# One-core DLRM tower: top-layer units gathered into every fourth step, rows begun eight steps ahead, weight pieces loaded in half lanes on ScalarE's queue, first lookups with places of their own

### Which function is being tuned?

```python
# ids (2048, 40), tables (rows, 32): 8 of the fields have tables of 1000 rows
e = jnp.stack([tbl_f[ids[:, f]] for f in range(40)], axis=1)      # (2048, 40, 32)
iidx, jidx = jnp.triu_indices(40, k=1)                            # 780 pairs
z = jnp.einsum('bpd,pde,bpe->bp', e[:, iidx], M, e[:, jidx])      # M (780, 32, 32)
h = jnp.concatenate([z, dense_ctx], axis=1)                       # (2048, 796)
h = jnp.maximum(h @ W_top1 + b_top1, 0.0)                         # 512
h = jnp.maximum(h @ W_top2 + b_top2, 0.0)                         # 256
y = h @ W_top3                                                    # (2048, 1)
```

### What was edited?

Seven things. (1) The top-layer units, dealt before as one or two in most steps, are dealt as 3 or 4 in each fourth step (3, 7, 11, ...). (2) Turns of blocks come at other, even steps, mostly eight or more ahead of the block's first use, and the last block meets its targets in the order 1, 2, 3, 0, 4 to 9. (3) The wait of SyncE for the store of y is moved a chunk later, and block 4's rows go ahead of the wait for z_last. (4) A piece of W is loaded for one half of the lanes only, by ScalarE's queue, in a ring of 8 with a lead of 6; head and tail change halves from piece to piece. (5) 10 pieces instead of 4 are cut before chunk 0's steps; the other 16 at every second step instead of 22 at every step. (6) The small tables come in two parts on ScalarE's queue. (7) The first eight lookups have hit arrays, index rows and banks of their own, so that none waits for another.

```diff
-GROUPS = [(n, m) for n in range(BLOCKS) for m in range(n + 1)]
+LAST_TARGETS = [1, 2, 3, 0, *range(HOT + 2, BLOCKS)]
+GROUPS = [(n, m) for n in range(BLOCKS) for m in (LAST_TARGETS if n + 1 == BLOCKS else range(n + 1))]
...
-RAW_RING = 4
+RAW_RING = 8
+RAW_LEAD = 6
...
-SPLIT_START = 4
+SPLIT_START = 10
 SPLIT_AFTER = [0] * NG
 for g in range(PIECES - SPLIT_START):
-    SPLIT_AFTER[g] = 1
+    SPLIT_AFTER[2 * g + 1] = 1
...
-TURN_STEP = {4: 3, 5: 7, 6: 12, 7: 19, 8: 27, 9: 36}
-FIRST_TURN_STEP = {3: 2, 4: 7, 5: 12, 6: 17, 7: 23, 8: 30, 9: 38}
-NEXT_TURN_STEP = {0: 40, 1: 49, 2: 51, 3: 53}
+TURN_STEP = {4: 2, 5: 6, 6: 12, 7: 20, 8: 28, 9: 36}
+FIRST_TURN_STEP = {3: 2, 4: 6, 5: 10, 6: 16, 7: 22, 8: 30, 9: 36}
+NEXT_TURN_STEP = {0: 38, 1: 48, 2: 50, 3: 54}
...
-LOOK_UP_STEP = {19: 0, 20: 1, 24: 2, 25: 3, 41: 4, 42: 5, 45: 6, 46: 7}
+LOOK_UP_STEP = {19: 0, 20: 1, 24: 2, 25: 3, 39: 4, 40: 5, 43: 6, 44: 7}
...
-MASK_AFTER = {21: 0, 26: 1, 43: 2, 46: 3}
+MASK_AFTER = {21: 0, 26: 1, 41: 2, 45: 3}
...
-MLP_PART = dealt(MLP_UNITS, [(step, 0 if step % 4 == 2 else 2 if step % 4 == 3 and step < 17 else 1) for step in range(3, 34)]
-                 + [(step, 1) for step in range(35, NG) if step % 4 in (0, 3)])
-LAST_PART = dealt(MLP_UNITS, [(step, 0 if step % 4 == 2 else 2) for step in range(3, 28)])
+MLP_PART = dealt(MLP_UNITS, zip(range(3, NG, 4), (4, 3, 4, 3, 4, 3, 4, 3, 4, 4, 0, 2)))
+LAST_PART = dealt(MLP_UNITS, zip(range(3, 28, 4), MLP_DEPTH))
...
-EARLY_PART = dealt(EARLY, [(step, 0 if step % 4 == 2 or step == 49 else 2 if step in (29, 33, 37, 41, 53) else 1)
-                           for step in range(OWN_FROM, NG - 1)])
+EARLY_PART = dealt(EARLY, [(step, H1T) for step in range(OWN_FROM + 3, NG, 4)])
...
+        half = [slice(s * (P // 2), (s + 1) * (P // 2)) for s in range(2)]
+        raw = [stage[half[s % 2], s // 2 * RAW:(s // 2 + 1) * RAW] for s in range(RAW_RING)]
...
+        oh_first = [S[:, 2 - f // 4 + f // 2 % 2, f % 2 * QT:(f % 2 + 1) * QT, :] for f in range(6)]
+        oh_first += [oh[:, f, :, :] for f in range(2)]
...
             def store_y(c):
                 sp.wait_ge(mlp_kept, (c + 1) * MLP_ITEMS)
                 sp.dma_start(t_out[c], y[:, :]).then_inc(y_out, FULL)
+
+            def free_y(c):
                 sp.wait_ge(y_out, (c + 1) * FULL)
                 sp.sem_inc(y_free, 1)
...
+            for n in range(HOT + 2):
+                load_s(0, n)
...
             for c in range(CHUNKS):
                 last = c + 1 == CHUNKS
                 if c > 0:
...
+                    load_s(c, 4)
                     sp.wait_ge(z_last, c)
                     load_dense(c)
-                    for n in range(HOT + 2, 7):
-                        load_s(c, n)
-                    if not last:
-                        load_qp(c + 1, 2)
+                    if c > 1:
+                        free_y(c - 2)
+                    load_s(c, 5)
+                    load_s(c, 6)
                 load_s(c, 7)
+                if c > 0 and not last:
+                    load_qp(c + 1, 2)
+                load_s(c, 8)
...
+            def load_piece(n):
+                s = n % RAW_RING
+                if n >= RAW_RING:
+                    act.wait_ge(weights_split, n - RAW_RING + 1)
+                act.dma_start(raw[s], t_m[half[s % 2], n * RAW:(n + 1) * RAW]).then_inc(raw_in[s], FULL)
...
             def split_heads(n):
                 s = n % RAW_RING
+                if RAW_RING <= n + RAW_LEAD < PIECES:
+                    load_piece(n + RAW_LEAD)
                 act.wait_ge(raw_in[s], (n // RAW_RING + 1) * FULL)
-                nc.scalar.activation(W[:, EMB + n * RAW:EMB + (n + 1) * RAW], raw[s], ACT.Copy).then_inc(heads_split, 1)
+                nc.scalar.activation(W[half[s % 2], EMB + n * RAW:EMB + (n + 1) * RAW], raw[s], ACT.Copy).then_inc(heads_split, 1)
...
             def split_tails(n):
                 part = slice(EMB + n * RAW, EMB + (n + 1) * RAW)
                 dve.wait_ge(heads_split, n + 1)
-                nc.vector.tensor_tensor(W[P // 2:P, part], raw[n % RAW_RING][P // 2:P, :], W[P // 2:P, part].bitcast(F32),
+                nc.vector.tensor_tensor(W[half[1 - n % 2], part], raw[n % RAW_RING], W[half[n % 2], part].bitcast(F32),
                                         ALU.subtract).then_inc(weights_split, 1)
```

More of the change, by code:

```diff
@@ L198, in build_tower @@
         w2 = stage[:, ZT * HID1:].rearrange("p (t h) -> p t h", t=H1T)
-        raw = [stage[:, s * RAW:(s + 1) * RAW] for s in range(RAW_RING)]
-        assert RAW_RING * RAW <= ZT * HID1 + H1T * HID2
+        half = [slice(s * (P // 2), (s + 1) * (P // 2)) for s in range(2)]
+        raw = [stage[half[s % 2], s // 2 * RAW:(s // 2 + 1) * RAW] for s in range(RAW_RING)]
+        assert RAW_RING // 2 * RAW <= ZT * HID1 + H1T * HID2
         hot_raw = z[:, 0:len(SMALL), :].rearrange("p f (t w) -> p f t w", t=QT)
@@ L205, in build_tower @@
         qp_half = h1[:, 3, 0:P].bitcast(F16).rearrange("p (w b) -> p w b", w=2)
+        oh_first = [S[:, 2 - f // 4 + f // 2 % 2, f % 2 * QT:(f % 2 + 1) * QT, :] for f in range(6)]
+        oh_first += [oh[:, f, :, :] for f in range(2)]
+        late_qp = X[:, X_SLOTS - 4:, :].rearrange("p s b -> p (s b)").bitcast(F16).rearrange("p (k w f b) -> p k w f b", k=2, w=2, f=2)
+        qp_first = [qp[:, k, :, :, :] for k in range(2)] + [late_qp[:, k, :, :, :] for k in range(2)]
         t_ps = ctx.enter_context(nc.psum_tensor("t_ps", [P, 2, PER, CHUNK], F32))
@@ L212, in build_tower @@
         mlp_ps = ctx.enter_context(nc.psum_tensor("mlp_ps", [P, 2 * CHUNK], F32))
+        first_banks = [hot_ps[:, :].rearrange("p (f b) -> p f b", f=2), mlp_ps[:, :].rearrange("p (f b) -> p f b", f=2),
+                       t_ps[:, 1, 0:2, :], t_ps[:, 1, 2:4, :]]
         hot_ids_in = sem("hot_ids_in")
@@ L217, in build_tower @@
         consts_in = sem("consts_in")
-        hot_in = sem("hot_in")
+        hot_in = [sem(f"hot_in{b}") for b in range(HOT)]
         mlp_in = sem("mlp_in")
@@ L221, in build_tower @@
         idx_in = [sem(f"idx_in{p}") for p in range(2)]
+        first_qp_in = [sem(f"first_qp_in{k}") for k in range(2 * HOT)]
         qp_in = [sem(f"qp_in{p}") for p in range(2)]
@@ L267, in load_ids, with load_top @@
                 sp.dma_start(idx[c % 2][:, :], t_ids[c]).then_inc(idx_in[c % 2], FULL)
[L269 to L273, removed]
+            def load_top():
+                sp.wait_ge(weights_split, PIECES)
+                sp.dma_start(w1, t_w1.rearrange("(t p) h -> p t h", p=P)).then_inc(mlp_in, FULL)
+                sp.dma_start(w2, t_w2.rearrange("(t p) h -> p t h", p=P)).then_inc(mlp_in, FULL)
             def load_dense(c):
@@ L312, in _ @@
                 sp.dma_start(t_qp[:, :, w].rearrange("c k f (h y) -> (c k) (f h y)", y=P), qp_half[:, w, :]).then_inc(qp_out, FULL)
+            sp.dma_start(picks[:, :], t_pick).then_inc(consts_in, FULL)
             sp.dma_start(ident[:, :], t_ident).then_inc(consts_in, FULL)
-            sp.dma_start(picks[:, :], t_pick).then_inc(consts_in, FULL)
-            load_piece(0)
             sp.wait_ge(qp_out, 2 * FULL)
[L317 to L329, removed]
+            for k in range(2 * HOT):
+                sp.dma_start(qp_first[k], t_qp[0, k].partition_broadcast(P)).then_inc(first_qp_in[k], FULL)
+            for n in range(HOT + 2):
+                load_s(0, n)
+                if n == 1:
+                    load_ids(1)
+                    load_dense(0)
             load_qp(1, 0)
             load_qp(1, 1)
[L332 to L345, removed]
+            for n in range(HOT + 2, 7):
+                load_s(0, n)
             load_qp(1, 2)
-            sp.wait_ge(weights_split, PIECES)
-            sp.dma_start(w1, t_w1.rearrange("(t p) h -> p t h", p=P)).then_inc(mlp_in, FULL)
-            sp.dma_start(w2, t_w2.rearrange("(t p) h -> p t h", p=P)).then_inc(mlp_in, FULL)
             for c in range(CHUNKS):
@@ L373, in _ @@
                     store_y(c - 1)
+            free_y(CHUNKS - 2)
             store_y(CHUNKS - 1)
@@ L422, in turn, with look_up @@
                 last.then_inc(turned, 1)
-            def look_up(c, f, bank, first=False):
+            def look_up(c, f, first=False):
                 k = f // 2
@@ L427, in look_up @@
                     pe.wait_ge(masked, mask_of(c, k))
-                elif f % 2 == 0 and k >= 2:
-                    pe.wait_ge(masked, k - 1)
                 pe.wait_ge(oh_built, look_up_of(c, f) + 1)
+                bank = first_banks[k if first else 0][:, f % 2, :]
+                hits = oh_first[f] if first else oh[:, f % OH_RING, :, :]
                 terms = [(t, part) for t in range(QT) for part in range(2)]
                 for t, part in terms:
-                    last = pe.matmul(bank[:, f % 2 * CHUNK:(f % 2 + 1) * CHUNK], T[:, f, t, part, :], oh[:, f % OH_RING, t, :],
+                    last = pe.matmul(bank, T[:, f, t, part, :], hits[:, t, :],
```

(84 more changed lines are left out.)

13 lines of the change are left out of this document (6 added, 7 removed).

### What did one profiled run look like?

The page is one execution under the profiler, slowest core; times in us unless marked ns, Lnnn a source line. Parts: engine busy times, 40 slices in busy tenths (PEclk is TensorE's granted clock), DMA queues, the critical chain, the costliest instruction groups (busy, mean ns, idle before and its releaser), DMA issues.

```text
span 814.9 us, 16564 instructions
## 1 busy us (share of the span) xinstructions
PE 683.0 (84%) x6160; PEld 469.8 (58%) x6160; DVE 587.6 (72%) x607; ACT 207.6 (25%) x460; POOL 494.8 (61%) x516
## 2 busy tenths in 40 slices
PE   2436656888999899988999899988999899999998
PEld 1324334556665576655666676656666566566665
DVE  3567875687788677776787677776778677776774
ACT  2224510312241132313241132314141132311101
POOL 6777633457774777377773777377764777475000
PEclk9997777999999999999999999999999999999999
DMA  7578663355333534354333533254434533353110
GB/s 209 167 224 253 206 197 85 88 139 150 95 104 105 156 80 110 82 160 121 105 106 97 162 76 107 77 169 110 118 93 123 148 88 111 86 160 92 40 39 1
DMA packets 87181, 98.58 MB, mean 121 GB/s; under 512 B 17464, under 2 KB 68416, under 8 KB 86976
## 3 DMA queue, kind: packets, MB, share of 16 engines
q1 hardware_dynamic: 70720, 89.09, 34.7%
q0 software_dynamic: 16384, 8.42, 7.4%
HBM read 76.40 MB, written 21.05 MB: 120 GB/s over the span
## 4 chain that ended last, share of the span: by engine, by line
PE 51%; DMA 20%; DVE 13%; issue 8%; SPq 7%; ACT 1%; DVEq 0%; ACTq 0%
PE t_ps L448 18%; PE z_ps L462 17%; DMA s_rows<-HL 11%; PE mlp_ps L482 8%; DVE prod L681 8%; SPq L296 6%; DMA S<-s_rows 4%; PE hot_ps L433 4%; DVE picked L671 2%; DMA stage<-in_m 2%; DVE W L651 2%; DMA out_y<-y 2%; SPq L281 1%; PE turn_ps L418 1%; PE mlp_ps L497 1%
## 5 line engine op out<-in xcount | busy, mean ns | idle before, releaser
L390 POOL DMA_INDIRECT E<-in_tbl,idx x512 | 494.6, 966 | 253.3 <-issue 153.8
L681 DVE TENSOR_TENSOR prod<-t_ps,X 128x1024 f32<-128x1024 f32 (+1 forms) x440 | 504.4, 1171 | 182.0 <-PE t_ps L448 108.8
L448 PE MATMUL t_ps<-S,W 128*128 128x256 f32 x1680 | 303.3, 310 | 100.6 <-DVE prod L681 37.4
L448 PEld LDWEIGHTS t_ps<-S,W 128*128 128x128 f32 x1680 | 233.3, 196 | 193.8 <-DVE prod L681 85.6
L462 PE MATMUL z_ps<-prod,picks 128*32 128x256 f32 x3360 | 223.5, 397 | 0.1
L462 PEld LDWEIGHTS z_ps<-prod,picks 128*32 128x32 f32 x3360 | 106.4, 112 | 88.2 <-issue 22.1
L482 PE MATMUL mlp_ps<-z,stage 128*128 128x256 f32 x392 | 112.7, 384 | 1.7 <-ACT h L590 1.1
L567 ACT ACTIVATE X<-turn_ps 128x256 f32<-128x256 f32 x80 | 30.7, 384 | 202.7 <-PE turn_ps L421 161.1
L482 PEld LDWEIGHTS mlp_ps<-z,stage 128*128 128x128 f32 x392 | 63.2, 191 | 5.8 <-ACT h L590 3.7
L433 PE MATMUL hot_ps<-oh,T 128*128 128x256 f32 x240 | 46.9, 321 | 21.6 <-DVE oh L665 15.7
L433 PEld LDWEIGHTS hot_ps<-oh,T 128*128 128x128 f32 x240 | 35.5, 198 | 32.5 <-issue 25.0
(11 more groups left out here) (36 smaller groups left out, 127.2 us busy)
## 6 DMA issues: line engine op xcount, KB each, us to landing
S<-s_rows SPq DMA_DIRECT2D x320, 128.0 KB
s_rows<-HL SPq DMA_DIRECT2D x80, 256.0 KB
stage<-in_m SPq DMA_DIRECT2D x26, 480.0 KB, 5.4
E<-in_tbl,idx POOLq DMA_INDIRECT x512
qp<-qp_rows SPq DMA_DIRECT2D x32, 256.0 KB, 3.4
stage<-in_w SPq DMA_DIRECT2D x1, 1792.0 KB, 8.4
z<-in_hot SPq DMA_DIRECT2D x1, 1024.0 KB, 5.0
dense<-in_dense SPq DMA_DIRECT2D x8, 128.0 KB, 4.0
```

The source lines that it names most:

```text
L390: pool.indirect_dma_start(out=E[:, e % E_RING, bt, s * EMB:(s + 1) * EMB], out_offset=None, in_=tables[f], in_offset=bass.IndirectOffsetOn ...
L448: last = pe.matmul(t_ps[:, (g + par) % 2, a, :], W[:, end - P:end], S[:, S_SLOT[n], a, :], start=True, stop=True)
L681: nc.vector.tensor_tensor(prod[:, g % PROD_RING, 0:size, :], t_ps[:, (g + par) % 2, 0:size, :], X[:, x_slot(m, par), :].unsqueeze(1).broad ...
```

### What were the times without the change?

| what | before |
|---|---|
| time, median of 3 (lowest to highest) | 818.97 us (817.74 to 820.16) |
| time of the profiled execution; its span | 817.12 us; 814.9 us |
| granted TensorE clock, mean | 0.969 |
| busy: TensorE, VectorE, ScalarE, GpSimd | 683.0, 587.6, 207.6, 494.8 us |
| in 40 to 60 us: TensorE, VectorE busy | 6.79, 12.09 of 20 us, clock 1.00 |
| in 80 to 100 us: TensorE, VectorE busy | 13.49, 16.06 of 20 us, clock 0.71 |
| in 120 to 150 us: TensorE, VectorE busy | 19.37, 16.09 of 30 us, clock 0.83 |
| in 600 to 700 us: TensorE, VectorE busy | 91.14, 76.63 of 100 us, clock 1.00 |
| first multiply of chunk 0 in the chain of waits | 42.17 us |
| in the chain: 30 sums; 4 products; 4 top-layer matmuls (2 units) | 1.86; about 0.7; 0.87 us |
| one full multiply on VectorE (360 of them) | 1.22 us |
| one tail of a piece on VectorE (26 of them) | 1.16 us |

### What happened to the run time?

Faster: a run takes 6.5% less time than it did.

The kernel after takes 767.88 us (median of 4, 761.74 to 769.25) against 819.57 us (817.74 to 821.45): a ratio of 0.9355, with a 95% interval from 0.9299 to 0.941. 775 us were forecast, with a range of 758 to 798.

A forecast was written before the change was run, and what follows sets the result against it. Waits, not a busy engine, bound chunk 0; TensorE and VectorE taking turns bound the other seven. 819 - 25 (chunk 0) - 3 (start) - 21 (seven chunks) = 770, stated as 775 us because gains seldom come through whole; range 758 to 798.

The forecast's parts named there:

- the start: Before chunk 0's steps: first lookups no longer wait in turn, but six more tails stand ahead of step 0; about 3 us gained.
- the seven later chunks: Chunks after chunk 0, where TensorE and VectorE take turns: net 3 us gained per chunk, 21 us in all.
- rows and the y store: Seven later chunks: rows begun earlier, with no wait for y's store in between, remove most of 8.0 us per 200 us, 3 us per chunk.
- sums without a unit ahead of them: Seven later chunks: no top-layer unit (0.43 us) ahead of sums VectorE waits for; perhaps 1.5 us gained per chunk.
- long visits: Seven later chunks: three or four units plus a product just exceed VectorE's two multiplies in store; 1.5 us charged per chunk.
- chunk 0: First chunk, closing at 178.1 us: some 25 of TensorE's 31.2 us of long waits before products should go.
- the cause that the forecast named: Chunk 0: pieces and row reads share SyncE's queue in order and hold each other up; removing this gains some 25 us.
- the way to a slower kernel: Visits starve VectorE 0.8 us in ten places, 8 us net per chunk, while chunk 0 gains only 20: 855 us; slower 0.04.
- The other half of that way: Chunk 0 gains only 20 us because half-speed clock and VectorE's tails still hold it; part of the 855 us case.

### Why was the prediction right, and which of its terms were not?

**The main cause.** The kernel became 6.5% faster (767.9 us against 819.6). In the profiled executions 28.3 of 48.3 us come from the seven chunks after the first (627.7 to 599.4 us) and 19.9 us from the time up to the close of chunk 0. In the seven chunks it is one effect of two parts that need each other: top-layer units gathered in visits of three or four at every fourth step, and turns of blocks (with lookups and the last block's order of targets) at other steps, far enough ahead. With the units spread again these seven took 613.7 us. With turns, lookups and the last block's targets put back alone they took 623.8 us, and with SyncE's order put back as well 627.9 us, all of the gain lost. No run took turns, lookups and targets apart. The units gathered in the kernel before made it 1% slower (826.7 us, 638.7 for the seven). VectorE's busy time never changed (472.8 and 474.1 us); its waits for sums fell from 65.8 to 14.6 us and for products from 87.8 to 48.0, against 62.0 instead of 0.7 us for turned blocks. The granted clock is no part of the gain: TensorE had 6.8 us at its lower level in these seven chunks before and 17 us after. TensorE's own busy time fell too, from 576.2 to 562.3 us for the same matmuls; with the units spread again it was 573.6. Whether that is shorter work or short waits within it is not shown.

**Right: the total and the direction.** 775 us were forecast (a sum of 770), 767.9 measured. That they lie so close is in part luck: the start came out 9 us worse than its term and the seven chunks 7 us better than theirs.

**Mis-sized: the seven later chunks, 21 us forecast, 28.3 measured.** The forecast was 3 us per chunk for rows and the y store, 1.5 for sums without a unit ahead of them, less 1.5 for long visits. TensorE's waits for rows (21.0 us, and 4.3 us of waits that the profile puts down to nothing) fell to 8.5 us, all of the second kind, so by 2.4 us per chunk: near the forecast. SyncE's order with its wait for y's store is worth 7.2 us of the seven chunks by itself. But the waits for sums fell by 51.2 us, 7.3 per chunk, and not 1.5; with the units spread again they were back at 60.8 us. On the other side stood not the starving of VectorE by long visits (waits for products fell too) but the wait for turned blocks, 8.8 us more per chunk, which was not foreseen. The errors partly cancelled. The sum also added the parts as if they were independent, while the visits are worth 14.3 us with the new steps and cost up to 11.0 us with the old ones.

**Why they need each other.** A visit of four units keeps TensorE for 1.7 to 1.9 us. VectorE bridges that with multiplies of 1.22 us already in store, if nothing else hangs on TensorE meanwhile. Per chunk (1 to 6) the visits are worth about 4.0 us more with the new steps than with the old ones; 2.4 of it lie in steps 8 to 12, 1.7 in steps 36 to 48, and the rest adds up to about nothing. The second part is seen step by step. With the old steps the turn of the next chunk's first block stood right behind the visit of step 39. VectorE, which works in order, waited 2.77 us for ScalarE's copy of it before a multiply whose product was ready, and multiply 40 started 4.32 us after multiply 39. With the turn at step 38 that is 1.64 us. Steps 8 to 12, the first use of block 4, took 9.04 us before, 11.60 with the visits alone and 6.79 after; with the old turns but SyncE's new order it was 8.49, with the new turns but SyncE's old order 8.39. A further part is the granted clock, which the forecast left out of these chunks. With the visits alone TensorE stood idle 3.71 us for block 4's rows and then had half the clock for 3.4 us, so that a visit took 2.88 us instead of 1.9. The clock fell in twelve places of the seven chunks (41 us in all) against two before (6.8 us). At 1.3 to 1.5 us each, as measured in steps 44 to 48, the ten further falls make an estimated 13 to 15 us, so they alone can account for the 11.0 us by which the visits made that kernel slower. No run holds the clock fixed, so how the waits and the clock share in it is not shown.

**Right in size, wrong in cause: chunk 0.** 25 us were forecast from TensorE's long waits (31.2 us), read as pieces and rows in each other's way on SyncE's queue. From its first multiply to its close chunk 0 went from 142.8 to 116.8 us, 26.0 less. But with the pieces back on that queue and the rest kept it was 114.9 us. With the pieces wholly as before, in full lanes, a ring of four and on SyncE's queue, it was still 120.6 us: the cause that the forecast named is worth 3.8 of the 26.0 us beside the other changes. Full lanes in a ring of four gave 120.0, four pieces instead of ten before step 0 gave 117.0, the old steps of turns 121.7, old steps and SyncE's order 126.3. None of the single parts put back costs 6 us, and the two groups that were put back together, steps with SyncE's order (9.5 us) and pieces (3.8), leave 12.7 us that no run gave back. Either the groups cover for each other, or the rest lies in what no run put back. The trace of the kernel before shows SyncE held for 6.33, 8.83 and 9.07 us by pieces that wait for a place; but with the pieces as before and the new steps a hold of 12.62 us was there too, and chunk 0 took 120.6 us all the same. Nor did the clock change: from the first multiply to the close it was 0.84 before and 0.81 after. One further change is seen in the trace and was missed in the forecast: the top layers' weights, 2.3 MB, no longer go out ahead of block 7's rows. Those could be read back 9.4 us after their store before and 2.0 us after; steps 24 to 28 went from 13.76 to 7.53 us. No run put these weights back alone, and how the 26 us split among the parts stays open.

**Wrong: the start, 3 us gained forecast, 6.1 us lost measured.** The first lookups did become free of each other, but their index rows came late. The first multiply went from 35.3 to 41.4 us. ScalarE's queue asks for the small tables and eight pieces from 0.75 us on, and the 32 KB stores of the index rows, issued by SyncE at 5.2 us, land only after 9.2 to 10.6 us (3.1 to 3.3 before), and the later of them stands in the chain of waits with its 10.60 us. With the pieces on SyncE's queue behind those stores they took 1.9 us, the first multiply came at 36.8 us and the kernel took 760.6 us. The forecast priced the queue that issues and not the transfers in flight. The Trainium skill states in "DMA: Bandwidth & Descriptors", section "Issuing engines are not separate DMA queues", that transfers started by different engines run on the same 16 DMA engines and interleave. This case's traces agree, with 10.6 against 1.9 us. The six more tails ahead of step 0 count as well: with four pieces instead of ten ahead the first multiply came at 36.7 us although the stores landed as late as ever (median 10.5 us). The two remedies gave 4.6 and 4.7 us of the 6.1 that were lost, so they overlap, and no run applied both.

**Not met: the way to a slower kernel.** Long visits that starve VectorE were priced at 8 us per chunk. A loss exists, at 1.6 us per chunk, where the visits come without the new steps (638.7 against 627.7 us over seven chunks), and there it may be the clock alone. The other half of that way, a chunk 0 held by the half-speed clock, was not met either: the clock stayed as low (0.84 and 0.81), and chunk 0 still gained 26.0 us.

### What carries over to other kernels?

Price an optional batch of matmuls by what stands right behind it in the same queues. In this kernel a batch filled the slack of a double buffer, but every short product that another engine must have before its next long operation belongs ahead of it. Test two such parts together as well as apart; here one alone lost 1% and was worth 2% beside the other. Look at the granted clock when a schedule leaves TensorE idle for a few microseconds: the price of the wait may go on after it, though the same wait did not bring a fall each time here. Moving a bulk load to an idle engine's queue also moves it forward in time, so look for the small transfer at the head of the critical chain that it now runs beside.

### What did the runs show that was not expected?

- A small store took as long as the bulk loads beside it: two of 32 KB took 9.2 to 10.6 us beside 3.3 MB from another queue in the first 20 us, 3.1 to 3.3 us in the kernel before, 1.9 us with those loads behind them.
- The same change of dealing moved the seven later chunks by +11.0 us in one kernel and by -14.3 us in the other, and the old steps with visits gave 638.7 or 627.9 us in two kernels that differ only outside this stretch in their program, apart from how W was loaded. Most of that difference lies in steps 8 to 12 (11.60 and 10.06 us per chunk). The clock fell there in five of chunks 1 to 6 in the one and in two in the other; over the whole stretch it was at its lower level for 41 and 27 us, worth up to 7 of the 10.8 us. Why it fell more often is open.
- Undoing a part gave a lower median than the kernel after twice: 760.6 us with the pieces on SyncE's queue (ratio 0.9232 to 0.9305, against 0.9299 to 0.941), 763.5 us with four pieces ahead (0.927 to 0.9348). Both intervals overlap that of the kernel after, the first barely. In both profiles the gain is in the start (36.8 and 36.7 us to the first multiply instead of 41.4).
